# A transformer block on one core: when the context is normalised, how the first ring runs, and who clips in the feed-forward

## The edit

In the setup the transposed context is loaded ahead of the rows. VectorE makes the queries right after the latents' layer norm; the context statistics run between the key projections. ScalarE normalises the rows in place, TensorE transposes them between the fills of the first unit's ring (one chunk in every second fill from the fifth on), ScalarE evicts once, and GpSimd makes both halves. The first unit's ring takes two banks in every fill, in two slots of two banks (`T4` and the free half of `S`). ScalarE evicts the key projections twice, in place of a VectorE copy. Only one group of queries is spread ahead of the ring; the others after units 0, 1 and 3.

In the feed-forward layer ScalarE evicts with Relu of LIMIT less the value, which clips; the signs are undone in later operations, and `b` takes one more Relu on ScalarE. The output of the second product has two sets of banks, `fs` two buffers, and VectorE takes the next expert's products before it adds this one's. Only the columns in use of `w1` are loaded, ScalarE makes the high half and VectorE, after the second expert's products, the low half. Loops over experts are unrolled. Cut to the core:

```diff
-        def ring_bank(e):
-            return 2 if e % 2 else 0
+        WIDE, NARROW, FIRST = T4[:, 0:2, :], T4[:, 2:3, :], S4[:, 2:4, :]
+        slot_used, ring_before = {}, []
+
+        def add_event(kind, n, at, banks, slot):
+
+            ring_before.append(slot_used.get(slot))
+            slot_used[slot] = len(ring)
+            ring.append((kind, n, at, banks, (WIDE, NARROW, FIRST)[slot]))
...
-        add_max(0, 0, UBANKS)
+        for at in range(0, UBANKS, 2):
+            add_event("max", 0, at, 2, at % 4)
...
+            sp.dma_start(xres[:, :, :], x.rearrange("(t p) d -> p t d", p=P)).then_inc(ld_x, 16)
             sp.dma_start(cst[:, :], consts).then_inc(ld_cst, 16)
-            sp.dma_start(xres[:, :, :], x.rearrange("(t p) d -> p t d", p=P)).then_inc(ld_x, 16)
+            sp.dma_start(cT, ctx_t).then_inc(ld_ctx_t, 16)
...
-            sp.dma_start(w1f, w1).then_inc(ld_w1, 16)
+            kq = 2 * H * D1
+            sp.dma_start(w1f[:, 0:kq].rearrange("p (h n) -> p h n", n=D1),
+                         w1[:, 0:2 * kq].rearrange("p (h n) -> p h n", n=P)[:, :, 0:D1]).then_inc(ld_w1, 16)
+            sp.dma_start(w1f[:, kq:], w1[:, 2 * kq:]).then_inc(ld_w1, 16)
...
-            def cn_low(c, b):
-                n = bass.ds(512 * c, 512)
-                pool.wait_ge(yf_ready, c + 3)
-                pool.wait_ge(cn_done, c + 2)
-                nc.gpsimd.tensor_tensor(cn_lo[:, n], yf[:, b, :], cn_hi[:, n], ALU.subtract).then_inc(cn_done, 1)
-
-            with pool.Fori(0, KC // 2) as i:
-                for b in range(2):
-                    cn_low(2 * i + b, b)
-            cn_low(KC - 1, 0)
...
-            pool.wait_ge(ld_w1, 32)
-            step(nc.gpsimd.tensor_scalar(w1f, w1f, SW, None, ALU.mult))
-            kq = w1f[:, 0:2 * H * P].rearrange("p (h n) -> p h n", n=P)[:, :, 0:D1]
-            kq_hi, kq_lo = (w[:, 0:2 * H * D1].rearrange("p (h n) -> p h n", n=D1) for w in (w1_hi, w1_lo))
-            nc.gpsimd.tensor_copy(kq_hi, kq)
-            step(nc.gpsimd.tensor_copy(w1_hi[:, 2 * H * D1:], w1f[:, 2 * H * P:]))
-            nc.gpsimd.tensor_tensor(kq_lo, kq, kq_hi, ALU.subtract)
-            nc.gpsimd.tensor_tensor(w1_lo[:, 2 * H * D1:], w1f[:, 2 * H * P:], w1_hi[:, 2 * H * D1:],
-                                    ALU.subtract).then_inc(w1_split, 1)
-
+            for c in range(KC):
+                n = slice(512 * c, 512 * (c + 1))
+                pool.wait_ge(yf_ready, c + 1)
+                nc.gpsimd.tensor_copy(cn_hi[:, n], yf[:, c % 2, :]).then_inc(cn_hi_ready, 1)
+                pool.wait_ge(cn_hi_ready, c + 1)
+                nc.gpsimd.tensor_tensor(cn_lo[:, n], yf[:, c % 2, :], cn_hi[:, n], ALU.subtract).then_inc(cn_done, 1)
+
+            for e in range(E0):
+                pool.wait_ge(ld_ew[e % EWBUF], 16 * (e // EWBUF + 1))
+                nc.gpsimd.tensor_scalar(nbias[:, e % EWBUF, :], ewb[:, e % EWBUF, 3 * P:3 * P + 2], -1.0, LIMIT,
+                                        ALU.mult, ALU.add).then_inc(nb_ready, 1)
...
-            act.wait_ge(ld_ctx_t, 16)
-            for i in range(4):
-                nc.scalar.activation(cT_hi[:, i * PIECE:(i + 1) * PIECE], cT[:, i * PIECE:(i + 1) * PIECE],
-                                     ACT.Copy, scale=SA).then_inc(cT_hi_ready, 1)
-            act_sqrt(act, 2, cstd, cvar)
-            act.sem_inc(yf_ready, 2)
-
-            def scaled(c, b):
-
-                act.wait_ge(tr_done, c + 3)
-                act.wait_ge(cn_done, c + 1)
-                nc.scalar.activation(cn_hi[:, bass.ds(512 * c, 512)], S4[:, b, :], ACT.Identity, bias=ln1c[:, 3:4],
-                                     scale=ln1c[:, 2:3])
-                nc.scalar.activation(yf[:, b, :], S4[:, b, :], ACT.Identity, bias=ln1c[:, 3:4],
-                                     scale=ln1c[:, 2:3]).then_inc(yf_ready, 1)
-
-            with act.Fori(0, KC // 2) as i:
-                for b in range(2):
-                    scaled(2 * i + b, b)
-            scaled(KC - 1, 0)
+            def context():
+
+                act_sqrt(act, 2, cstd, cvar)
+                act.wait_ge(crow_ready, 1)
+                for c in range(KC + 2):
+                    if c >= 2:
+                        act.wait_ge(tr_done, c - 1)
+                        if c >= 4:
+                            act.wait_ge(cn_done, c - 3)
+                        nc.scalar.activation(yf[:, c % 2, :], S4[:, c % 2, :], ACT.Identity, bias=ln1c[:, 3:4],
+                                             scale=ln1c[:, 2:3]).then_inc(yf_ready, 1)
+                    if c < KC:
+                        for t in range(4 * c, 4 * c + 4):
+                            last = nc.scalar.activation(c_raw[:, t, :], c_raw[:, t, :], ACT.Identity,
+                                                        bias=cshift[:, t:t + 1], scale=crstd[:, t:t + 1])
+                        last.then_inc(c_normal, 1)
...
+                if g == 1:
+                    act.wait_ge(ld_ctx_t, 16)
+                    nc.scalar.activation(cT_hi[:, W0KEY:SK], cT[:, W0KEY:SK], ACT.Copy, scale=SA)\
+                        .then_inc(cT_hi_ready, 1)
...
-                        nc.scalar.activation(wkf[:, n % 4, :], S4[:, n % 4, 0:WCK], ACT.Identity,
-                                             bias=qkcol[:, QUADS + g:QUADS + g + 1], scale=1.0 / SW).then_inc(wk_f, 1)
+                        for dst in (wkf[:, n % 4, :], wks[:, g, WCK * c:WCK * (c + 1)]):
+                            last = nc.scalar.activation(dst, S4[:, n % 4, 0:WCK], ACT.Identity,
+                                                        bias=qkcol[:, QUADS + g:QUADS + g + 1], scale=1.0 / SW)
+                        last.then_inc(wk_f, 1)
...
+                context()
...
-            def expert_ab(e, b):
-
+            def expert_act(e, between=None):
+
+                j = e % 2
+                act.wait_ge(nb_ready, e + 1)
                 act.wait_ge(h_ready, e + 1)
-                act.wait_ge(glu_done, e + 1)
-                nc.scalar.activation(fa[b % 2], S[:, 0, :], ACT.Identity, bias=ewb[:, b, 3 * P:3 * P + 1])\
-                    .then_inc(a_raw, 1)
-                act.wait_ge(s_ready, e + 1)
-                nc.scalar.activation(fb[b % 2], S[:, 1, :], ACT.Identity, bias=ewb[:, b, 3 * P + 1:3 * P + 2])\
+                if e >= 2:
+                    act.wait_ge(s_ready, e - 1)
+                nc.scalar.activation(fa[j], S[:, 0, :], ACT.Relu, bias=nbias[:, e % EWBUF, 0:1], scale=-1.0)\
+                    .then_inc(a_ready, 1)
+                nc.scalar.activation(fb[j], S[:, 1, :], ACT.Relu, bias=nbias[:, e % EWBUF, 1:2], scale=-1.0)\
                     .then_inc(h_read, 1)
-
-            def expert_sig(e, b):
+                if between:
+                    between()
                 act.wait_ge(a_ready, e + 1)
-                nc.scalar.activation(fsig[b % 2], fa[b % 2], ACT.Sigmoid, scale=ALPHA).then_inc(sig_ready, 1)
-
-            expert_ab(0, 0)
-            act.wait_ge(gmax_done, 1)
-            nc.scalar.activation(gate[:, :, :], lg[:, :, :], ACT.Exp).then_inc(gexp_done, 1)
-            act.wait_ge(gateT_ready, 1)
-            nc.scalar.copy(gT, T4[0:E0, 2:4, :].rearrange("p b n -> p (b n)")).then_inc(gateT_copied, 1)
-            nc.scalar.preload_act_table(ACT.Sigmoid)
-            expert_sig(0, 0)
-            for b in range(1, EWBUF):
-                expert_ab(b, b)
-                expert_sig(b, b)
-            with act.Fori(1, E0 // EWBUF) as i:
-                for b in range(EWBUF):
-                    expert_ab(EWBUF * i + b, b)
-                    expert_sig(EWBUF * i + b, b)
+                nc.scalar.activation(fsig[j], fa[j], ACT.Sigmoid, bias=ALPHA * LIMIT, scale=-ALPHA).then_inc(sig_ready, 1)
+                act.wait_ge(h_read, e + 1)
+                nc.scalar.activation(fb[j], fb[j], ACT.Relu, bias=2 * LIMIT, scale=-1.0).then_inc(b_ready, 1)
+
+            def gates():
+                act.wait_ge(ld_w1, 48)
+                nc.scalar.activation(w1_hi, w1f, ACT.Copy, scale=SW).then_inc(w1_hi_ready, 1)
+                act.wait_ge(gmax_done, 1)
+                nc.scalar.activation(gate[:, :, :], lg[:, :, :], ACT.Exp).then_inc(gexp_done, 1)
+                act.wait_ge(gateT_ready, 1)
+                nc.scalar.activation(gT, T4[0:E0, 2:4, :].rearrange("p b n -> p (b n)"), ACT.Copy, scale=-1.0)\
+                    .then_inc(gateT_copied, 1)
+                nc.scalar.preload_act_table(ACT.Sigmoid)
+
+            expert_act(0, gates)
+            for e in range(1, E0):
+                expert_act(e)
...
-            def ctx_transposes(c, b):
-                pe.wait_ge(xb_ready, c + 1)
-                pe.wait_ge(yf_ready, c + 1)
+
+            def ctx_transposes(c):
+                pe.wait_ge(c_normal, c + 1)
+                if c >= 2:
+                    pe.wait_ge(yf_ready, c - 1)
                 for u in range(4):
```

(191 more changed lines are left out.)

86 lines of the change are left out of this document (41 added, 45 removed).

## What the kernel has to compute

```python
x = x + _L0_xattn_ref(_layernorm(x), ctx, ctx, mask, ...)   # 16 heads of width 8, 6404 keys, 1024 queries
x = x + _L0_ffn_ref(_layernorm(x), ...)                     # 16 experts, top 4
x = x + _L1_xattn_ref(_layernorm(x), ctx, ...)              # 16 heads of width 64, context layer-normed
x = x + _L1_ffn_ref(_layernorm(x), ...)                     # 8 experts, top 2
# in _L0_ffn_ref, for every expert e:
h = jnp.einsum('th,ehd->etd', xn, w1) + b1[:, None, :]
a = jnp.minimum(h[..., ::2], LIMIT)
b = jnp.clip(h[..., 1::2], -LIMIT, LIMIT)
s = a * jax.nn.sigmoid(ALPHA * a) * (b + 1.0)
y = jnp.einsum('eti,eih->eth', s, w2) + b2[:, None, :]
```

## Baseline

| what | us |
|---|---|
| median of 3 runs (2168.25 to 2170.4) | 2168.53 |
| the profiled execution | 2170.38 |
| its span | 2168.6 |
| busy: TensorE / VectorE / ScalarE / GpSimd | 1875.8 / 1877.1 / 1594.7 / 44.8 |
| last of 13 context chunks transposed (chain of waits) | 69.6 |
| drain of the first ring begins (chain) | 135.5 |
| first transposes of the maxima of unit 0 (chain) | 178.6 |
| first exponentials of the window stage in the chain | 189.1 |
| first attention ends, residual added (chain) | 495.6 |
| rank comparisons of the gates (chain) | 517.6 to 538.5 |
| period of one expert (VectorE L1624 at 572.17 and 578.98) | 6.81 |

### Its profile

One profiled execution on the slowest core, in us unless ns is written; L12 is line 12 of the kernel. 1 busy time (PEld: TensorE's weight loads), 2 busy tenths in 40 slices (PEclk: granted clock), 3 DMA queues, 4 the chain that ended last, 5 costly groups with the idle time before them and its releaser, 6 DMA issues.

```text
span 2168.6 us, 63580 instructions
## 1 busy us (share of the span) xinstructions
PE 1875.8 (86%) x28767; PEld 1100.4 (51%) x28767; DVE 1877.1 (87%) x1977; ACT 1594.7 (74%) x1610; POOL 44.8 (2%) x25
## 2 busy tenths in 40 slices
PE   0477888882785999999999999999999999999986
PEld 0221222211443566666666666666666666666663
DVE  6877888847787999998998999999999999899965
ACT  2423666671344999999898998989999889899960
POOL 0300000004000000000000000000000000000000
PEclk9856999996897999999999999999999999999997
DMA  4000000001010000000000000000000000000000
GB/s 152 0 1 1 1 1 1 1 1 66 18 46 1 2 3 3 2 3 2 3 2 3 3 3 2 3 2 3 2 3 3 3 3 3 2 3 2 3 2 10
DMA packets 8439, 19.82 MB, mean 9 GB/s; under 512 B 1250, under 2 KB 5892, under 8 KB 7916
## 3 DMA queue, kind: packets, MB, share of 16 engines
q1 hardware_dynamic: 7480, 11.53, 1.8%
q10 hardware_dynamic: 692, 4.24, 0.5%
HBM read 15.24 MB, written 0.52 MB: 7 GB/s over the span
## 4 chain that ended last, share of the span: by engine, by line
PE 60%; DVE 26%; ACT 7%; issue 4%; DMA 1%; DVEq 1%; SPq 0%; ACTq 0%
PE S L1154 19%; PE A L1171 8%; PE A L1175 7%; PE A L1173 7%; DVE probs L1389 5%; PE A L904 5%; PE A L940 4%; DVE xhat L1703 4%; DVE arena L1700 4%; ACT arena L782 3%; ACT arena L787 3%; DVE arena L1683 2%; PE A L1088 2%; DVE arena L1695 1%; DMA arena<-in_ctx 1%
## 5 line engine op out<-in xcount | busy, mean ns | idle before, releaser
L1154 PE MATMUL S<-arena 64*128 64x512 f16 x4896 | 600.9, 378 | 2.3 <-DVE arena L1683 1.4
L1700 DVE SCALAR_TENSOR_TENSOR arena<-arena 128x2048 f16<-128x2048 f32 x204 | 467.5, 2292 | 78.6 <-ACT arena L787 78.6
L1171 PEld LDWEIGHTS A<-arena 128*128 128x128 bf16 x4896 | 443.0, 98 | 140.2 <-issue 89.2
L1171 PE MATMUL A<-arena 128*128 128x65 f16 x4896 | 479.5, 193 | 9.7 <-DVE xhat L1703 6.4
L1173 PE MATMUL A<-arena 128*128 128x64 f16 x4896 | 476.6, 192 | 0.0
L782 ACT ACTIVATE arena<-S 128x1024 f32<-128x1024 f32 x408 | 396.2, 1024 | 92.4 <-PE S L1154 92.4
L1173 PEld LDWEIGHTS A<-arena 128*128 128x128 bf16 x4896 | 447.7, 98 | 0.0
L787 ACT ACTIVATE arena<-arena 128x2048 f32<-128x2048 f32 x204 | 390.0, 1912 | 6.5
L1154 PEld LDWEIGHTS S<-arena 64*128 64x128 f16 x4896 | 200.5, 94 | 268.2 <-issue 44.1
L1175 PE MATMUL A<-arena 128*128 128x65 f16 x3264 | 317.1, 194 | 0.0
L1175 PE MATMUL A<-arena,xhat 128*128 128x65 f16 x3264 | 317.0, 194 | 0.0
(11 more groups left out here) (234 smaller groups left out, 2454.4 us busy)
## 6 DMA issues: line engine op xcount, KB each, us to landing
arena<-in_ctx_t ACTq DMA_DIRECT2D x1, 3328.0 KB, 16.6
arena<-in_ew SPq DMA_DIRECT2D x16, 193.0 KB, 2.4
arena<-in_w SPq DMA_DIRECT2D x1, 2560.0 KB, 9.9
probs<-in_w ACTq DMA_DIRECT2D x1, 576.0 KB, 4.5
xres<-in_x SPq DMA_DIRECT2D x1, 512.0 KB, 6.2
arena<-in_wo SPq DMA_DIRECT2D x1, 512.0 KB, 3.8
arena<-in_we SPq DMA_DIRECT2D x1, 512.0 KB, 4.6
out_x<-xres SPq DMA_DIRECT2D x1, 512.0 KB, 3.2
```

The lines of the kernel that those rows point to most:

```text
L1154: last = nc.tensor.matmul(S4[:, 2 * half + a, :], k[rows, keys], q[rows, p % 2, n], start=(i == 0), stop=(i == 2))
L1171: nc.tensor.matmul(o, p_hi, v1[:, t, a, D1:VW], start=(t == 0 and q % 3 == 0 and a == 0), stop=False, skip_group_check=True)
L1700: nc.vector.scalar_tensor_tensor(out=plow1[g % 2], in0=w, scalar=EXP_LO, in1=hi, op0=ALU.max, op1=ALU.subtract).then_inc(low_done, 1)
```

## Expected

The prediction took VectorE's queue to bound the setup. Savings of 52 us (setup and window), 10 (rank comparisons) and 14 (expert loop) sum to 76 us, giving 2093 us, range 2079 to 2110.

## Measured

The edit saved 3.6% of the run time.

The changed kernel takes 2090.31 us (median, 2089.56 to 2092.33); the kernel before, run beside it, 2168.39 us. The ratio is 0.964 (95% interval 0.9624 to 0.9657): 78.1 us less. The two profiled executions have spans of 2168.6 and 2088.5 us, 80.1 apart.

The account below looks back on a forecast made before the run.

Parts of the forecast that it names:

- setup and window: First attention's setup and window stage together: 52 us saved, the largest term of the forecast sum.
- The queries no longer wait for the context: Setup: queries follow the latents, starting near 23 us; window branch begins near 50 us, not 100.53; about 50 us saved.
- Fewer spreads ahead of the ring: Setup before the first unit's score maxima: one spread of queries there, two in the window stage; 3 us less.
- The first ring at TensorE's half clock: First unit's 64 banks: about 3 us per two pairs and a chunk, against VectorE's 2.1; clock rising, 40 us expected.
- The form of the ring: First unit's 64 banks: 43 us in pairs and singles; pairs at 1.02 us would take 33, with chunks 40.
- The spreads in the window stage: Window stage, called busy: two spreads of queries fall there; no cost stated.
- GpSimd stops the rank comparisons: Feed-forward setup: GpSimd's weight split slows comparisons, 1995 ns against 758; without it 8 x 1.24 = 10 us go.
- The expert loop: Experts: 6.8 us each falls near 5.8, limited by first product plus two evictions; 16 us saved, less 2 for low half.

## Afterwards

### Why the prediction was right in its total, and in which steps not

The forecast was 2093 us (2079 to 2110); 2090.31 were measured. The main cause is the one foreseen: VectorE makes the first attention's queries before the context, whose layer norm runs beside the first ring. But several terms had the wrong size, and that the total came within 3 us is partly luck. The forecast's own terms for setup and window, 50 us for the queries, 3 for the ring and 3 for fewer spreads of queries ahead of it, add up to 56, where it wrote 52; where the other 4 us went, it doesn't say. 51.7 were measured, out of other parts.

**The queries no longer wait for the context: right.** The window branch, where the chosen form of the first attention begins, was forecast near 50 us and began at 52.2; 48.4 us saved for 50. The forecast took the 20.0 us from the first query work to the branch as it stood in the kernel before. Without the 7.0 us reduction that now falls between they took 23.0. Nearly all of the difference is one cast. In the changed kernel (start us, length us, engine, line; GpSimd's fill of the values' array first):

```profile
21.30 5.65 POOL L547 MEMSET arena<- 128x6656 f32 x1 [20.26 <-DVE arena L1306]
22.19 5.31 DVE L1317 CAST arena<-probs 128x1024 f16<-128x1024 f32 x1
30.19 0.69 DVE L1317 CAST arena<-probs 128x1024 f16<-128x1024 f32 x1
```

The cast of the first group took 5.31 us beside GpSimd's fill and ended 0.55 us after it; the same cast of the second group took 0.69. Before the change the first cast took 2.52 us, as it began 3.67 us into the same fill and ended 0.55 us after it. In the six kernels of the experiments too it ended 0.5 to 0.6 us after the fill, wherever it began. So the fill is the likely cause; a kernel without it there was not run. The cast lies on the chain of waits, and the hold costs about 4.6 us, 2.8 more than before.

Together with the ring, less what the window stage gave back, the setup brings 51.9 us: with the changed setup and the old feed-forward layer the kernel took 2117.2 us beside 2169.1. This is the main cause of the outcome, two thirds of it. More than half of that comes from laying the context chunks over the first ring: with all 13 chunks transposed ahead of the ring the kernel took 2118.5 us, 28.2 more than the changed one.

**Fewer spreads ahead of the ring: this step failed.** One group of queries in place of three is spread ahead of the ring, for 3 us saved in the forecast. The passes did shrink, from 4.84 to 1.62 us, but the lead grew only from 48.4 us at the branch to 48.7 at the first reduction. The last passes over the context statistics, which lay before the queries in the old order, now stand there; the first and the last ahead of the spread, of nine, from VectorE's timeline in the changed kernel:

```profile
82.48 0.25 DVE L1248 TENSOR_TENSOR small<-arena 128x52 f32<-128x52 f32 x1
84.55 0.10 DVE L1349 MEMSET small<- 128x52 f32 x1
```

These take 2.1 us, and two more behind the spread 0.7.

**The first ring at TensorE's half clock: this step failed.** The ring is the 64 banks of score maxima of the first unit, which TensorE fills and VectorE reduces. The forecast took about 3 us for two pairs of banks and a context chunk, from the half clock in this stretch, and 40 us for the ring, 3 less than before. The 32 reductions and their fills took 33.2 us (86.88 to 120.1). Four things were misjudged or unseen. The clock in the ring was 0.93, not 0.50. TensorE's pace would not have mattered for the pairs alone: with the chunks ahead and a granted clock of 0.55, VectorE was busy 31.5 of 32 us. Whether a chunk with its two pairs would hold the ring back at half clock, no run shows, and why the clock rose was not tested; it was 0.82 to 1.00 there in all six kernels with chunks between the fills, and 0.50 and 0.55 in the two without. The limit beside VectorE is ScalarE, which evicts and normalises the chunks, as its timeline in the changed kernel shows (start us, length us, engine, line):

```profile
104.98 0.78 ACT L591 ACTIVATE arena<-S,small 128x512 f32<-128x512 f32 x1
105.65 1.65 ACT L595 ACTIVATE arena<-arena,small 128x128 f32<-128x128 f32 x4
107.18 0.78 ACT L591 ACTIVATE arena<-S,small 128x512 f32<-128x512 f32 x1
```

One eviction and four row normalisations come every 2.20 us (107.18 less 104.98), against 1.87 us for two overlapping reductions; VectorE therefore waits 0.25 us at every second one. And reductions in a row begin 0.93 us apart, less than the 1.02 us that the forecast took. The Trainium skill's page "ScalarE: Activation LUTs", section "What ACT_TABLE_LOAD costs", puts an ACTIVATE with immediate scale and bias at 186 ns and 0.833 ns per element, with 93 ns more for each pointer operand; the estimate from it for 128 elements with two pointers is 479 ns. The trace agrees: 493 ns each.

**The form of the ring: right, and larger than taken.** With two banks and one in turn, in the old banks, the kernel took 2098.9 us, 8.5 more; the first exponential came 10.1 us later although the granted clock was 0.82 from 91 to 118 us, and the 64 banks took 43.3 us, no less than the 42.1 before the change at a clock of 0.50. The forecast had given the ring 3 us; the stretch from the first reduction to the transposing of the maxima became 6.8 us shorter (43.1 to 36.3), with one spread more in it.

**The spreads in the window stage: named, then left without a price.** The forecast put two spreads into the window stage, one more than before, and wrote no cost for it. The stage, from the first exponential to the added result, took 310.9 us for 306.5. With three spreads ahead of the ring it took 308.1 us, so 2.8 us are the price of one more spread there and what waits behind it; with two banks and one in turn in the first ring 309.3.

**GpSimd stops the rank comparisons: right, and undersized.** The comparisons took 20.9 us before and 5.5 after, 15.4 saved where 10 were forecast. The forecast took 758 ns, the mean of a second comparison line, for the undisturbed time; but that line was disturbed as well, and undisturbed both take 419 ns. With the split of the third layer's weights back on GpSimd the kernel took 2097.6 us, 7.3 more, and single comparisons took 2.96 and 6.21 us beside it. The Trainium skill's "GPSIMD Engine Reference", section "1. Specifications", says that GpSimd shares its SBUF interfaces with VectorE, with contention for VectorE instructions in a 2-port mode or with two SBUF inputs. The trace agrees: the comparisons have two inputs in SBUF, while the ring's reductions, which read PSUM, took 1.02 us with GpSimd busy 20.5 of 27 us.

**The expert loop: right in its mechanism, oversized.** The forecast was a period near 5.8 us, set by the first product and its two evictions into one pair of banks, 16 us saved less 2. TensorE's timeline in the changed kernel (start us, length us, engine, line):

```profile
503.17 3.67 PE L1093 MATMUL S<-arena 128*128 128x512 f32 x8 [0.57 <-ACT arena L733]
506.68 1.95 PE L1103 MATMUL A<-arena 128*128 128x128 f32 x16
509.19 3.67 PE L1093 MATMUL S<-arena 128*128 128x512 f32 x8 [0.57 <-ACT arena L733]
```

The period is 6.02 us: the product 3.67, the evictions 1.11 and 1.01, the steps between them 0.23; the second product fits in beside the evictions. From the end of the comparisons to the last addition 10.8 us were saved where 14 were forecast. The step saved 0.79 us per expert, not 1.0, which is 3.4 us less over 16. TensorE's first product for the second expert, in the gate stage, took 6.46 us at a granted clock of 0.57, where it took 5.23 at 0.72 before: 1.2 more. Against that the low half of the weights on VectorE cost 0.9 us, not 2: one step between first products took 6.97 us (509.19 to 516.16) in place of 6.02. The clips, which the change was named after, are the smaller part: back on VectorE, with the doubled banks kept, the kernel took 2095.8 us, 5.5 more, at a period of 6.28 us, and 2.4 us come from the pass for the low half, which costs more when VectorE sets the pace.

So the 77.9 us up to the last expert are 51.7 + 15.4 + 10.8, for 52 + 10 + 14 forecast. The comparisons gave 5.4 us more than forecast, and this covers what the expert loop fell short. The last 2.2 us of the spans' difference are no effect of the change that could be shown, as the last section tells; the medians are 78.1 us apart.

### What to carry to other kernels

When an engine runs a fixed queue, look for work in it whose result is needed only much later: here two thirds of the gain came from letting such work (the context's layer norm) run on the other engines beside a stretch that VectorE and TensorE had to themselves. Before taking a mean as the undisturbed time of an operation, look for its shortest single instances: the mean of 758 ns hid 419. When work moves to another time, look at what then runs beside it: here a cast beside a fill of 128x6656 on GpSimd took 4.6 us longer than alone, where before it had taken 1.8 longer. After a buffer becomes the limit, moving single passes between engines brings little; ask first which bank is written and read in turn.

### What the runs showed of the hardware that was not expected

**TensorE's clock in the last layer.** The lead grows by 2.2 us after the last expert. One place gives 3.0 us, more than the whole: the same eight instructions, before (first row) and after (second row), from the timelines near the end of each span:

```profile
2149.67 6.72 PE L1221 MATMUL S<-arena 128*128 128x512 f32 x8 [2.88 <-DVE xres L1762]
```

```profile
2072.06 3.70 PE L1230 MATMUL S<-arena 128*128 128x512 f32 x8 [3.09 <-DVE xres L1758]
```

Before them TensorE sat idle for 2.9 and 3.1 us. The granted clock was 0.69 from 2146 to 2157 us before and 1.00 from 2068 to 2077 after: at the lower of its two levels, 1.2 GHz, for most of the eight in one execution and at 2.4 GHz in the other, after almost the same idle time. The four runs of the kernel before also lie 3.0 us apart (2167.39 to 2170.4), and the profiled one is the slowest of them. So this difference goes with the execution; that it has anything to do with the change was not shown. The Trainium skill's "TensorE: Matmul & The Clock Gate", section "Part 1: The HAM clock gate", says that the gate's ratio takes only two values, half and full, and that the number of matmuls at the slow clock, counted from a kernel's start, varies from run to run. The two executions agree as far as they go, at a kernel's end: 6.72 and 3.70 us for the same work.

**GpSimd's casts and fills stop VectorE too, not only its arithmetic.** With the split back on GpSimd, a comparison that began at GpSimd's 2.76 us cast ended only with it (2.96 us). Beside a fill, whose record has no input, VectorE's cast of the queries took 5.31 us instead of 0.69, and ended 0.55 us after it. Scaling held VectorE too, but not up to its recorded end. In the kernel before, one comparison stood beside GpSimd's scaling:

```profile
513.45 13.13 POOL L549 TENSOR_SCALAR arena<-arena 128x5120 f32<-128x5120 f32 x1 [429.99 <-DMA small<-in_ln]
```

```profile
517.61 7.52 DVE L1588 TENSOR_TENSOR arena<-small 128x256 f32<-128x256 f32 x1
525.05 0.41 DVE L1589 TENSOR_TENSOR arena<-small 128x256 f32<-128x256 f32 x1
```

It was released 1.5 us before the scaling ended (525.1 and 526.6 us), and five comparisons then went by at 0.41 us. With the split back on GpSimd in the changed kernel the same happened: the first comparison took 0.73 us, and from 466.0 us on, 1.5 us before the end of the 7.95 us scaling, they went by at 0.41. So both traces show the same pattern. Why the release comes there, and whether the recorded end of such a pass is exact, these runs leave open.
